# Four graph layers in one kernel: norm of h folded into S and W2, conv2 in plain float32, sums moved to VectorE, new order of the work

**Profiler page.** One profiled execution on the slowest core, in us unless ns is written; L12 is line 12 of the kernel. 1 busy time (PEld: TensorE's weight loads), 2 busy tenths in 40 slices (PEclk: granted clock), 3 DMA queues, 4 the chain that ended last, 5 costly groups with the idle time before them and its releaser, 6 DMA issues. The chain is left out here.

```text
span 685.6 us, 16742 instructions
## 1 busy us (share of the span) xinstructions
PE 632.7 (92%) x3668; PEld 531.2 (77%) x3668; DVE 627.5 (92%) x2049; ACT 548.7 (80%) x2069; POOL 541.4 (79%) x1059
## 2 busy tenths in 40 slices
PE   4999999899999999999999999999999999999862
PEld 3778888787887888788788888878888887888751
DVE  4889999999999999999999999999999999999882
ACT  3668888788888888898888888888788888888863
POOL 2477978888797888979788897888889788887752
PEclk9999999999999999999999999999999999999996
DMA  8230212012121111212111221210122120000000
GB/s 289 100 108 2 78 63 72 17 53 77 64 79 62 37 43 63 77 63 79 63 25 54 63 78 64 78 63 14 65 64 79 62 79 31 6 14 32 2 32 31
DMA packets 18098, 41.55 MB, mean 61 GB/s; under 512 B 4304, under 2 KB 4816, under 8 KB 18000
## 3 DMA queue, kind: packets, MB, share of 16 engines
q1 hardware_dynamic: 18000, 40.48, 18.1%
HBM read 32.05 MB, written 8.42 MB: 59 GB/s over the span
## 5 line engine op out<-in xcount | busy, mean ns | idle before, releaser
L485 PE MATMUL bank_l<-wl,ax_t 128*128 128x256 f32 x512 | 133.2, 383 | 3.9 <-ACT ax_t L636 2.0
L1062 POOL TENSOR_TENSOR rstd_l<-var_eps_l,minus_half 128x1 f32<-128x1 f32 x192 | 111.9, 583 | 5.6
L485 PEld LDWEIGHTS bank_l<-wl,ax_t 128*128 128x128 f32 x512 | 96.8, 191 | 21.0 <-ACT ax_t L648 3.0
L744 DVE TENSOR_SCALAR x<-y,mean_var_l,rstd_l 128x256 f32<-128x256 f32 x128 | 90.7, 709 | 3.5 <-POOL rstd_l L1062 3.4
L1055 POOL TENSOR_TENSOR var_eps_l<-mean_var_l,eps_col 128x1 f32<-128x1 f32 x192 | 42.7, 222 | 55.6 <-ACT squares_l L677 45.7
L456 PE MATMUL bank_conv<-w_hi,sh_hi 128*128 128x256 f32 x256 | 70.4, 308 | 11.9 <-DVE sh_lo L897 11.4
L642 ACT ACTIVATE p_att<-em_att,nm_att 128x128 f32<-128x128 f32 x64 | 25.7, 402 | 60.0 <-DVE nm_att L978 60.0
L1127 POOL TENSOR_TENSOR x_b<-x,bl_row 128x256 f32<-128x256 f32 x64 | 46.8, 731 | 29.0 <-DVE x L744 29.0
L479 PE MATMUL bank_sh<-adj_sb,hn 128*128 128x128 f32 x512 | 68.2, 276 | 0.0
L677 ACT ACTIVATE squares_l<-y,shift_l 128x256 f32<-128x256 f32 x128 | 64.3, 503 | 2.1
L456 PE MATMUL bank_conv<-w_hi,z_hi 128*128 128x512 f32 x128 | 61.2, 478 | 4.0 <-DVE z_lo L874 3.3
(11 more groups left out here) (120 smaller groups left out, 2108.4 us busy)
## 6 DMA issues: line engine op xcount, KB each, us to landing
x_in<-in_x_nodes SPq DMA_DIRECT2D x16, 512.0 KB, 5.4
out_x<-out_st SPq DMA_DIRECT2D x16, 512.0 KB, 3.0
xt_in<-in_x_feats SPq DMA_DIRECT2D x15, 512.0 KB, 4.6
a_in<-in_adj_rows SPq DMA_DIRECT2D x16, 256.0 KB, 4.1
at_in<-in_adj_cols SPq DMA_DIRECT2D x16, 256.0 KB, 4.4
deg_row<-degrees_dram SPq DMA_DIRECT2D x15, 256.0 KB, 4.3
w_raw<-in_w_t SPq DMA_DIRECT2D x2, 512.0 KB, 6.2
w_raw<-in_w_t SPq DMA_DIRECT2D x2, 256.0 KB, 3.1
```

Source lines behind the costliest of these rows:

```text
L485: mm = pe.matmul(psum[:, 0:F], chunk(stationary, c), w[:, c], start=(c == 0), stop=(c == n - 1))
L744: dve.tensor_scalar(dst, Y[n][:, r], mean_var[n][:, r, 0:1], rstd[n][:, r:r + 1], ALU.subtract, ALU.mult).then_inc(normed[n], 1)
L1062: pool.tensor_tensor(rstd[n][:, r:r + 1], var_eps[n][:, r:r + 1], minus_half[:], ALU.pow).then_inc(rstd_ready[n], 1)
```

**Timings so far.**

- median of 3 runs: 688.29 us (685.47 to 690.96)
- profiled execution, its own time: 687.42 us
- its span: 685.6 us
- granted TensorE clock, share of full: 0.988
- TensorE busy (matmuls): 632.7 us (92%)
- VectorE busy: 627.5 us (92%)
- ScalarE busy: 548.7 us (80%)
- GpSimd busy: 541.4 us (79%)

**Computes.**

```python
def hypergraph_conv(x, adj, W, b):          # H = adj != 0, w = first row of adj
    Dn = 1 / (H @ w);  Be = 1 / H.sum(axis=1)
    m = Be[:, :, None] * einsum('nce,nch->neh', H, x @ W.T)
    return Dn[:, :, None] * einsum('nce,neh->nch', H, m) + b
def L0(x, adj):  return relu(concat([x, adj @ x / max(deg, eps)]) @ W.T)
def L1(x, adj):
    h = relu(hypergraph_conv(x, adj, W1, b1))                 # 512 wide
    h = (h - mean(h)) * rsqrt(var(h) + 1e-5) * gamma + beta   # the norm of h, "l1a"
    return hypergraph_conv(h, adj, W2, b2) + x
def L2(x, adj):  return adj @ (x @ W + b) / deg
def L3(x, adj):
    Wh = x @ W
    e = leaky_relu(Wh @ a1 + (Wh @ a2).T)
    att = softmax(where(adj > 0.5, e, NEG_INF), axis=1)
    return elu(att @ Wh)
for L in (L0, L1, L2, L3):  x = layernorm(x + L(x, adj))
```

**Modification.**

- h stays unnormalised. S is scaled by the norm's 1/std (`scale_s`, 128x128, in place of the 128x512 norm), and W2 is multiplied by gamma and has its column mean taken off once at the start, so that the mean of h drops out.
- The conv2 product takes one evicted copy of S h and the centred W2, four plain float32 matmuls in place of twelve float32r ones; the remainder (`split_sh`) goes.
- The leaky ReLU is a Prelu on ScalarE; mask product, leaky maximum and negated maximum on VectorE go, the masked sum gives the negated values and their minimum.
- The sums for the residual of L1, the bias of L2 and the elu move from GpSimd (and ScalarE) to VectorE, two of them fused.
- The mean and its shift are one 128x2 operation on VectorE, in place of two on ScalarE; eps is inside the bias of the squares, so GpSimd adds eps only for L2's norm.
- All engines have another order, with lags and leads of their own.

```diff
-            def conv2_product(b, k):
-                made(pe, sh_split, b, k)
...
-                split_product(bank_conv2[:, 0:F], [chunk(sh_hi[:, r], c) for c in range(HT)],
-                              [chunk(sh_lo[:, r], c) for c in range(HT)], w2_hi, w2_lo, conv2_done)
+            def conv2_product(g):
+                made(pe, sh_kept, g)
+                freed(pe, y_ready["l1b"], g, 1)
+                product(bank_conv2, sh_t[:, g % 2], w2_centred, HT, conv2_done)
...
+                aggregate(bank_sh, h[:, g % 2], s_scaled[:, g % 2], HT, sh_done)
...
+            def step(s):                      # TensorE
+                stage(l3_product, s, 6)
+                stage(l2_product, s, 5)
+                stage(conv2_aggregate, s, 4)
+                stage(conv1_aggregate, s, 3)
+                stage(l0_aggregate, s, 2)
+                stage(conv2_product, s, 4)
+                stage(l3_sources, s, 5)
+                stage(conv1_product, s, 3)
+                if s == 3:
+                    constant_rows()
+                stage_begun(l0_project, s, 1)
+                stage(l3_aggregate, s, 5)
+                stage(l2_aggregate, s, 4)
+                stage(adjacency, s, 0)
...
+            def leaky(g):                     # ScalarE
+                act.activation(e_att[:, r], bank_adj[:, 0:P], ACT.Prelu, bias=wh[:, r, 1:2],
+                               alpha=ALPHA).then_inc(e_att_ready, 1)
...
+            def variance(g, n):
+                act.activation(squares[n][:, r], Y[n][:, r], ACT.Square, scale=WIDTH[n] ** -0.5,
+                               bias=mean_shift[n][:, r, 1:2],
+                               accum_out=var_eps[n][:, r:r + 1]).then_inc(var_eps_ready[n], 1)
...
+            def means(g, n):                  # VectorE
+                dve.scalar_tensor_tensor(out=mean_shift[n][:, r], in0=by_sum[n][:],
+                                         scalar=y_sum[n][:, r:r + 1], in1=offset[n][:],
+                                         op0=ALU.mult, op1=ALU.add).then_inc(means_ready[n], 1)
...
+            def scale_s(g):
+                dve.tensor_scalar(s_scaled[:, r], adj_sb[:, g % 8, 0:P], rstd["l1a"][:, r:r + 1], None,
+                                  ALU.mult).then_inc(normed["l1a"], 1)
+            def beta_bias(g):
+                dve.scalar_tensor_tensor(out=bias_row[:, g % 2], in0=w2_beta_row[:],
+                                         scalar=dn_rowsum[:, s:s + 1], in1=b2_row[:],
+                                         op0=ALU.mult, op1=ALU.add).then_inc(bias_row_ready, 1)
+            def base_sum(g):
+                dve.scalar_tensor_tensor(out=base[:, r], in0=x1[:, r], scalar=2.0,
+                                         in1=bias_row[:, r], op0=ALU.mult, op1=ALU.add)\
+                    .then_inc(base_ready, 1)
+            def l2_bias(g):
+                dve.tensor_tensor(x2_b[:, r], x2[:, r], bl2_row[:], ALU.add).then_inc(x2_b_ready, 1)
+            def masked(g):
+                dve.tensor_tensor_reduce(em_att[:, r], e_att[:, r], penalty[:, i, j], -1.0, HIGHEST,
+                                         ALU.add, ALU.min, nm_att[:, r:r + 1]).then_inc(em_att_ready, 1)
+            def elu_sum(g):
+                dve.scalar_tensor_tensor(out=elu_x[:, r], in0=bank_l3[:, 0:F], scalar=0.0, in1=x3[:, r],
+                                         op0=ALU.max, op1=ALU.add).then_inc(elu_x_ready, 1)
...
+            def step(s):                      # GpSimd, all that is left
+                stage_begun(split_xt, s, 0)
+                stage(power, s, 4, "l1b")
+                stage(power, s, 2, "l0")
+                stage_group_begun(scale_group, s, 0)
+                stage_group_begun(scale_edges, s, -1)
+                stage(power, s, 3, "l1a")
+                stage(power, s, 7, "l3")
+                stage(add_eps, s, 4, "l2")
+                stage(power, s, 4, "l2")
```

More of the change, by code:

```diff
@@ L104, in build @@
         h = sb("h", [P, 2, H])
[L105 to L110, removed]
+        s_scaled = sb("s_scaled", [P, 2, P])
+        sh_t = sb("sh_t", [P, 2, HT * P])
+        bias_row = sb("bias_row", [P, 2, F])
         base = sb("base", [P, 2, F])
@@ L246, in build @@
         stats_ready = {n: sem(f"stats_{n}_ready") for n in DVE_NORMS}
-        moments_ready = {n: sem(f"moments_{n}_ready") for n in NORMS}
+        moments_ready = {n: sem(f"moments_{n}_ready") for n in DVE_NORMS}
         var_eps_ready = {n: sem(f"var_eps_{n}_ready") for n in NORMS}
@@ L284, in pair_made @@
[L284 to L324, removed]
+        CONSTS = 20
+        def made(eng, s, g):
+            eng.wait_ge(s, g + 1)
@@ new lines, in freed, with group_made, pair_made, loaded @@
+        def freed(eng, s, g, ring=2):
+            if g >= ring:
+                eng.wait_ge(s, g - ring + 1)
+        def group_made(eng, s, g):
+            eng.wait_ge(s, g - g % GROUP + GROUP)
+        def pair_made(eng, s, g):
+            eng.wait_ge(s, g - g % 2 + 2)
+        def loaded(eng, sems, g):
+            eng.wait_ge(sems[g // GROUP % 2], g // (2 * GROUP) * 16 + 16)
+        def run(step, lead, drain):
+            for s in range(-lead, GRAPHS + drain):
+                step(s)
@@ new lines, in stage, with stage_begun, stage_group, stage_group_begun @@
+        def stage(f, s, lag, *which):
+            if 0 <= s - lag < GRAPHS:
+                f(s - lag, *which)
+        def stage_begun(f, s, lag):
+            if s - lag > 0:
+                stage(f, s, lag)
+        def stage_group(f, s, lag):
+            if (s - lag) % GROUP == 0:
+                stage(f, s, lag)
+        def stage_group_begun(f, s, lag):
+            if s - lag > 0:
+                stage_group(f, s, lag)
+        def stage_pair(f, s, lag):
+            if (s - lag) % 2 == 1:
+                stage(f, s, lag)
@@ L343, in load_x, with load_adj @@
[L343 to L357, removed]
+            def load_adj(n):
+                i = n % 2
+                if n >= 2:
+                    sp.wait_ge(deg_sum, (n - 1) * GROUP)
+                    sp.wait_ge(an_ready, (n - 1) * GROUP)
+                    sp.wait_ge(h_ready, (n - 1) * GROUP)
+                    sp.wait_ge(w_col_ready, (n - 1) * GROUP)
+                    sp.wait_ge(penalty_ready, (n - 1) * GROUP)
+                sp.dma_start(a_in[:, i], adj[n]).then_inc(a_loaded[i], 16)
+                sp.dma_start(at_in[:, i], adj_t[n]).then_inc(at_loaded[i], 16)
@@ new lines, in load_x, with turn_degrees @@
+            def load_x(n):
+                i = n % 2
+                if n >= 2:
+                    sp.wait_ge(xt_split, (n - 1) * GROUP)
+                    sp.wait_ge(y_ready["l0"], (n - 1) * GROUP)
+                sp.dma_start(xt_in[:, i], x_t[n]).then_inc(xt_loaded[i], 16)
+                sp.dma_start(x_in[:, i], x[n]).then_inc(x_loaded[i], 16)
+            def turn_degrees(n):
+                i = n % 2
+                sp.wait_ge(deg_inverted, n * GROUP + GROUP)
+                sp.dma_start(degrees_dram[n], deg_inv[:, i]).then_inc(deg_stored, 16)
+                sp.wait_ge(deg_stored, n * 16)
+                sp.dma_start(deg_row[:, i], degrees_dram[n].partition_broadcast(P))\
@@ L380, in _ @@
                 sp.dma_start(dst, src).then_inc(late_loads, 16)
[L381 to L398, removed]
+            load_adj(1)
+            load_x(1)
+            turn_degrees(1)
+            for n in range(2, G):
+                load_adj(n)
+                turn_degrees(n)
+                load_x(n)
+                if n >= 4:
+                    store(n - 4)
+            for n in range(G - 4, G):
+                store(n)
             for i in range(2):
-                store(last, i)
-            for i in range(2):
-                sp.wait_ge(stored[i], 16 * (G // 2) + 16)
+                sp.wait_ge(stored[i], G // 2 * 16 + 16)
         @block.tensor
@@ L408, in chunk, with bank_free @@
                 return t[:, c * P:(c + 1) * P]
[L410 to L418, removed]
+            def bank_free(g, own, other, ahead):
+                if g > 0:
+                    made(pe, own, g - 1)
+                if g + ahead >= 0:
+                    pe.wait_ge(other, min(g + ahead + 1, GRAPHS))
             def constant_rows():
-                pe.wait_ge(an_ready, GROUP)
                 pe.wait_ge(late_loads, 16 * LATE)
                 for c in range(HT):
-                    mm = pe.matmul(bank_conv2[:, 0:F], beta_col[:, c:c + 1].to_broadcast([P, P]),
-                                   w2_raw[:, c], start=(c == 0), stop=(c == HT - 1))
+                    pe.matmul(bank_conv2[:, 0:F], beta_col[:, c:c + 1].to_broadcast([P, P]),
+                              w2_raw[:, c], start=(c == 0), stop=(c == HT - 1))
                 for a in range(2):
@@ L429, in constant_rows @@
                         col = attn_col[:, a * KT + c:a * KT + c + 1]
-                        mm = pe.matmul((bank_l2, bank_l3)[a][:, 0:F], col.to_broadcast([P, P]),
```

(248 more changed lines are left out.)

630 lines of the change are left out of this document (181 added, 449 removed).

**Estimate beforehand.** VectorE was taken as the tighter limit before, TensorE after: 0.3 us more work a graph, gaps closing by about 0.7, so 10.1 to 9.7 us; 64 x 0.4 = 26 us less gives 662 us, 80% range 638 to 688.

**Outcome.** Slower: a run takes 12.6% more time than it did.

The changed kernel takes 776.58 us (median; 772.1 to 778.78) against 689.62 us for the kernel before in the same runs: 1.126 times as long, 95% interval 1.118 to 1.134. The profiled execution took 774.9 us, its span is 773.0 us, and the granted TensorE clock fell from 0.988 to 0.963 of full.

What follows compares the result with a forecast made beforehand.

Steps and rivals of the forecast that it cites:

- Fill and drain as before: Start and end of the kernel, outside the steady graphs: predicted to take as long as before, no change in time.
- Relief of VectorE from GpSimd's additions: VectorE, with four of five large additions taken from GpSimd: 0.9 us a graph relief, leaving VectorE near 8.9 us.
- TensorE gets 0.3 us more a graph: Conv2 product: eight plain float32 matmuls (1.73 us) replace twelve split ones (1.44 us); TensorE becomes the limit.
- TensorE's gaps close by 0.7 us: TensorE's gaps behind VectorE: predicted to close by about 0.7 us a graph, so a graph falls from 10.1 to 9.7 us.
- The other side: TensorE has no gaps to give; 0.3 us a graph lands whole, 19 us, about 707 us; slower given 0.13.

**Why the prediction was wrong.**

The forecast was 662 us (638 to 688); 776.58 us were measured. The main cause of the loss is the new order of the load queue: the x loads of a group of four graphs stand behind the turn of that group's degrees through memory (a store and its reload), are issued 3 us before their use and land 6.5 us after their issue, and the wait runs from ScalarE to VectorE to TensorE once in four graphs. With x put ahead of the turn alone, the kernel went from 776.6 to 726.9 us: 49.6 of the 87 us by which the change made it slower.

- **"Fill and drain as before", and loads always in time.** This is the step that failed. The prediction summed durations of engine work and said nothing of the queue that feeds them, though the change reorders that queue too. The kernel's whole diff, beyond the cut shown above, had the sign: ahead of the x loads of a group, the turn of the previous group gave way to that of the group itself, and it waits for a VectorE result that is made only 5 us ahead of x's use (at 309.0, against 314.0). That cost 49.6 us. At the start the same kind of slip, VectorE taking the second group's adjacency in its first step while the load stood behind ten constants, cost some 5 to 7 us: with that load put ahead of them, and x ahead of the turn, the kernel took 720.4 us, and VectorE's wait fell from 7.63 to 1.85 us.
- **Relief of VectorE from GpSimd's additions, 0.9 us a graph, to 8.9 us.** Right in kind, wrong in size, and so the second step that failed. The two norms that averaged 0.73 us fell to 0.41, and a graph that has none of the work done once per group keeps VectorE busy for 8.63 us. But the mean over a group is 9.59 us, against 9.68 before: a relief of 0.09 us. The four mean-and-shift operations, called tiny, take 0.87 us together (measured with x ahead of the turn, 38 graphs: 16.8 + 8.2 + 8.2 us). And two GpSimd operations that were kept, once in four graphs, now meet VectorE where TensorE waits for it. The first, 1.04 us, starts with the norm of L1, which takes 1.11 us in place of 0.41. The second held a mean-and-shift operation for 1.26 us in place of 0.21; with x ahead of the turn it starts with the norm too, which then takes 1.60 us while TensorE stands for 1.40. Calling the two later in GpSimd's step, with x ahead of the turn and no work removed, brought the kernel from 726.9 to 706.4 us.
- **TensorE gets 0.3 us more a graph and becomes the limit.** The size was about right: eight products take 1.8 us from start to the next matmul, 1.73 was forecast. The role was wrong: with half of that product left out, an estimated 0.87 us a graph or 55 us in all, and x ahead of the turn, the kernel took 718.9 us, only 8 us less. So TensorE's work alone does not set the time of a graph, though its busy share was 96%. That waits between the engines set it follows from this and was not shown by itself.
- **A graph falls from 10.1 to 9.7 us, since TensorE's gaps close by 0.7 us.** No row stood behind the 0.7: from 200 to 600 us of the profile before, TensorE was idle for 14 of 400 us, 0.35 us a graph, so a gain of 0.7 had to come out of what counts as busy. One graph in four took 9.78 us; the others took 10.2, 11.1 and 14.3. With the three places put right together (x ahead of the turn, the two GpSimd operations later, the second group's adjacency ahead of the constants) the mean is 10.21 us, still not 9.7.
- **The other side: the added TensorE work lands whole, 707 us.** The direction came true, the mechanism did not: the trial with half of the conv2 product left out puts that work at some 8 us at the most.

On the two engines that collide, the Trainium skill, "SBUF — State Buffer", section "SBUF: two separate sides", says that the port pair that VectorE and GpSimd share is an exclusive lock, held for the whole instruction. The trace agrees for two operations that were held: the norm beside a 1.52 us GpSimd operation took 1.60 us, and the residual of L3, with both operands in SBUF, took 0.84 us in place of 0.41 beside one of 1.57 us. Not every operation was held: one with an operand in PSUM took its usual 0.48 us beside a GpSimd operation of 1.05 us, and a statistics operation with one operand in SBUF its usual 0.43 us.

Open: with the three places put right together the kernel still takes 701.5 us against 688.3, where the forecast was 26 us faster, so some 39 us of the miss have no cause shown. VectorE is busy for 26 us less than before (601.3 against 627.5 us) and waits more. Which of the waits between VectorE, ScalarE and GpSimd in the new order holds a graph at 10.2 us was not tried.

**What to carry to other kernels.**

When a change reorders the queue that issues loads, follow one load: what stands ahead of it, which result that waits for, in which step the result is made, and in which step the load is used. Here the queue stood for some 40 us in each group on one result, and the load behind it, put ahead of that wait, went out 25 us before the next store of degrees. And moving work off an engine that collides with another does not end the collisions; look, in the orders of both engines, at what the operations that stay will start beside. Here it paid to let them start beside a VectorE operation that reads PSUM.

**What the runs showed of the hardware.**

A stop of TensorE is paid twice. After TensorE had stood idle for 2.19 us at a late x, eight float32 products took 2.72 us in place of 1.89, TensorE's busy time in that step was 11.55 us in place of 9.76, and its granted clock was 0.88 of full in the mean, a mixture of its two levels, 2.4 and 1.2 GHz; with the x loads ahead it was 1.00 in all four steps of a group. The same 512 KB load of x landed 6.5 us after its issue (median) when it went out between the reload of the degrees, the other x load, the store and the two adjacency loads, and 3.3 us after it when only the other x load went with it.
